# A linear-attention block in one launch: the decayed biases of Q formed on ACT, and all engines in a new order

### What is the reference?

```python
h = layernorm(x)
Q = relu(h @ Wq.T + bq) * decay          # decay = exp(-pos / 512), one number per token
K = relu(h @ Wk.T + bk) * decay
V = h @ Wv.T + bv
KV, Ksum = K.T @ V, K.sum(tokens)        # per head
x = x + ((Q @ KV) / (Q @ Ksum + eps)) @ Wo.T + bo
h = layernorm(x)
x = x + (silu(h @ ternary(W_up).T) * (h @ ternary(W_gate).T)) @ ternary(W_down).T
```

### What does the change do?

GpSimd forms `decayed_b` for K alone; the four tiles for Q are formed by ACT from the same operands, with a semaphore of their own. The lists of GpSimd, ACT, VectorE and TensorE are put into a new order throughout; six of the eighteen warming matmuls go. Cut to the first stage:

```diff
@@ GpSimd
-            def decay_biases(n):
+            def decay_bk():
                 for t in range(T):
-                    last = nc.gpsimd.tensor_scalar(decayed_b[:, t, part(n)], b_all[n], decay[:, t:t + 1], 0.0,
+                    last = nc.gpsimd.tensor_scalar(decayed_b[:, t, part(0)], b_all[0], decay[:, t:t + 1], 0.0,
                                                    ALU.mult, ALU.add)
-                last.then_inc(s_b_decayed, 1)
+                last.then_inc(s_bk_decayed, 1)
...
-            decay_biases(0)
+            decay_bk()
             low_of_weight(0)
             pool.wait_ge(filled, 1)
             rstd_and_shift(0)
-            pool.wait_ge(bqo_in, 16)
-            decay_biases(1)
             low_of_weight(1)
+            x_and_bias(0, 0)
             low_of_k(0, 0)
             low_of_k(1, 0)
             low_of_y(0, 0)
             low_of_y(1, 0)
-            x_and_bias(0, 0)
+            x_and_bias(1, 0)
             low_of_xT(0, 1)
             low_of_xT(1, 1)
             rstd_and_shift(1)
             round_weight(0, wu_raw)
-            x_and_bias(1, 0)
-            low_of_k(0, 1)
             round_weight(1, wg_raw)
+            low_of_y(0, 1)
             rstd2_first(0)
             rstd2_first(1)
-            low_of_y(0, 1)
+            low_of_k(0, 1)
...
@@ ACT
+            def decay_bq():
+                act.wait_ge(cst_in, 16)
+                act.wait_ge(bqo_in, 16)
+                for t in range(T):
+                    last = nc.scalar.mul(decayed_b[:, t, part(1)], b_all[1], decay[:, t:t + 1])
+                last.then_inc(s_bq_decayed, 1)
...
+            high_of_xT0(0)
             high_of_weight(0)
-            high_of_xT0(0)
             high_of_xT0(1)
-            high_of_y(0, 0)
             high_of_weight(1)
+            decay_bq()
             high_of_k(0, 0)
             relu_k(0, 0)
             high_of_k(1, 0)
             relu_k(1, 0)
+            high_of_y(0, 0)
             high_of_y(1, 0)
             sum_abs(0, wu_raw)
-            sum_abs(1, wg_raw)
+            high_of_xT(0, 1)
             copy_ksum(0)
-            high_of_xT(0, 1)
             high_of_xT(1, 1)
             copy_kxT(0, 0)
+            sum_abs(1, wg_raw)
             copy_kxT(1, 0)
...
@@ VectorE
+            low_of_xT0(0)
             norm1_var(0)
-            low_of_xT0(0)
             centre_weight(1)
-            norm1_first(0)
             low_of_xT0(1)
             bias_k(0, 0)
             bias_k(1, 0)
+            norm1_first(0)
+            bias_q(0, 0)
             norm1_first(1)
-            bias_q(0, 0)
             bias_q(1, 0)
             q_times_ksum(0)
...
             norm2(0, 0)
+            bias_q(0, 1)
             norm2(1, 0)
             low_of_y2T(0)
-            bias_q(0, 1)
...
@@ TensorE
-            keep_warm(2)
+            keep_warm(1)
             pe.wait_ge(cst_in, 16)
             turn_x0(0)
+            mean_of_weight(1)
             turn_x0(1)
-            mean_of_weight(1)
             project_k(0, 0)
             project_k(1, 0)
-            keep_warm(3, down_ps[1])
             project_q(0, 0)
             project_q(1, 0)
             pe.wait_ge(filled, 1)
             sum_k(0)
             high_kx(0, 0)
-            sum_scale(0)
             keep_warm(2, down_ps[1])
             low_kx(0, 0)
-            keep_warm(1, down_ps[1])
+            keep_warm(2, down_ps[1])
             high_kx(1, 0)
             low_kx(1, 0)
+            sum_scale(0)
+            project_k(0, 1)
             sum_scale(1)
-            keep_warm(2, down_ps[1])
             sum_kv(0)
-            project_k(0, 1)
...
```

More of the change, by code:

```diff
@@ L240, in preln_block @@
         s_xT0, s_xT_hi, s_xT_lo = sem("xT0_ps"), sem("xT_hi_done"), sem("xT_lo_done")
-        s_b_decayed, s_decayed_rstd = sem("b_decayed"), sem("decayed_rstd_done")
+        s_bk_decayed, s_bq_decayed, s_decayed_rstd = sem("bk_decayed"), sem("bq_decayed"), sem("decayed_rstd_done")
         s_kqps, s_kq = sem("kq_ps"), sem("kq_done")
@@ L485, in _ @@
             round_weight(0, wu_raw)
-            x_and_bias(1, 0)
-            low_of_k(0, 1)
             round_weight(1, wg_raw)
+            low_of_y(0, 1)
             rstd2_first(0)
             rstd2_first(1)
-            low_of_y(0, 1)
+            low_of_k(0, 1)
+            low_of_k(1, 1)
             add_halves_of_k(1)
-            low_of_k(1, 1)
             add_pair_of_k(1)
@@ L496, in _ @@
             low_of_hidden(0, 0)
+            x_and_bias(0, 1)
             low_of_hidden(1, 0)
             rstd_and_shift(2)
+            x_and_bias(1, 1)
+            low_of_hidden(2, 0)
             low_of_xT(0, 2)
-            x_and_bias(0, 1)
-            low_of_hidden(2, 0)
-            x_and_bias(1, 1)
             low_of_xT(1, 2)
@@ L507, in _ @@
             rstd2_of(1)
+            low_of_k(0, 2)
             low_of_hidden(5, 0)
-            low_of_y(1, 2)
-            low_of_k(0, 2)
             add_halves_of_k(2)
@@ L513, in _ @@
             low_of_k(1, 2)
+            low_of_y(1, 2)
             low_of_hidden(7, 0)
+            rstd_and_shift(3)
+            low_of_hidden(0, 1)
+            low_of_hidden(1, 1)
             x_and_bias(0, 2)
-            rstd_and_shift(3)
+            x_and_bias(1, 2)
             low_of_xT(0, 3)
-            x_and_bias(1, 2)
-            low_of_hidden(0, 1)
             low_of_xT(1, 3)
-            low_of_hidden(1, 1)
-            x_and_bias(0, 3)
             low_of_y(0, 3)
-            x_and_bias(1, 3)
             low_of_hidden(2, 1)
@@ L531, in _ @@
             add_pair_of_k(3)
-            low_of_hidden(5, 1)
             low_of_k(1, 3)
             low_of_y(1, 3)
+            low_of_hidden(5, 1)
             low_of_hidden(7, 1)
+            x_and_bias(0, 3)
             low_of_hidden(0, 2)
             low_of_hidden(1, 2)
-            rstd2_of(3)
+            x_and_bias(1, 3)
             low_of_hidden(2, 2)
             low_of_hidden(3, 2)
+            rstd2_of(3)
             low_of_hidden(4, 2)
@@ L690, in _ @@
             high_of_m(0)
+            scales_of_up()
+            norm1(0, 1)
+            high_of_y(0, 1)
+            sign_weight(0, quT)
             high_of_k(0, 1)
+            sign_weight(1, qgT)
+            high_of_k(1, 1)
+            high_of_y2T(0)
             relu_k(0, 1)
[L693 to L699, removed]
             relu_k(1, 1)
@@ L704, in _ @@
             silu_of_up(0, 0)
+            high_of_xT(0, 2)
+            silu_of_up(1, 0)
             copy_ksum(1)
-            silu_of_up(1, 0)
+            high_of_xT(1, 2)
+            silu_of_up(2, 0)
             high_of_hidden(0, 0)
             sign_weight(2, qdT)
-            high_of_xT(0, 2)
-            silu_of_up(2, 0)
             copy_kxT(0, 1)
@@ L713, in _ @@
             high_of_hidden(1, 0)
-            high_of_xT(1, 2)
             silu_of_up(3, 0)
+            silu_of_up(4, 0)
+            scale_of_out()
+            high_of_hidden(2, 0)
             high_of_qz(0, 1)
-            high_of_hidden(2, 0)
             norm1(0, 2)
-            silu_of_up(4, 0)
+            high_of_hidden(3, 0)
             high_of_qz(1, 1)
@@ L722, in _ @@
             norm1(1, 2)
-            scale_of_out()
-            silu_of_up(5, 0)
-            high_of_hidden(3, 0)
             high_of_y(0, 2)
             high_of_hidden(4, 0)
+            silu_of_up(5, 0)
             high_of_y2(0, 1)
-            high_of_hidden(5, 0)
             high_of_y2(1, 1)
             high_of_k(0, 2)
+            relu_k(0, 2)
+            high_of_hidden(5, 0)
             silu_of_up(6, 0)
             high_of_y(1, 2)
-            silu_of_up(7, 0)
-            relu_k(0, 2)
@@ L736, in _ @@
             high_of_k(1, 2)
             relu_k(1, 2)
+            high_of_hidden(6, 0)
+            silu_of_up(7, 0)
+            silu_of_up(0, 1)
+            silu_of_up(1, 1)
             copy_ksum(2)
-            silu_of_up(0, 1)
-            high_of_hidden(6, 0)
             high_of_hidden(7, 0)
-            high_of_xT(0, 3)
-            silu_of_up(1, 1)
+            silu_of_up(2, 1)
+            high_of_hidden(0, 1)
             copy_kxT(0, 2)
             copy_kxT(1, 2)
+            high_of_qz(0, 2)
@@ L746, in _ @@
+            high_of_hidden(1, 1)
+            silu_of_up(3, 1)
             norm1(0, 3)
-            silu_of_up(2, 1)
-            high_of_qz(0, 2)
-            high_of_hidden(0, 1)
             high_of_qz(1, 2)
-            high_of_hidden(1, 1)
+            high_of_m(2)
+            high_of_xT(0, 3)
             high_of_xT(1, 3)
-            high_of_m(2)
+            high_of_hidden(2, 1)
+            high_of_hidden(3, 1)
+            high_of_y(0, 3)
             norm1(1, 3)
-            silu_of_up(3, 1)
@@ L756, in _ @@
-            high_of_y(0, 3)
             silu_of_up(4, 1)
-            high_of_hidden(2, 1)
+            high_of_k(0, 3)
             high_of_y2(0, 2)
+            high_of_y2(1, 2)
             silu_of_up(5, 1)
-            high_of_hidden(3, 1)
```

(239 more changed lines are left out.)

### Where does the old version spend its time?

How to read it: one execution, slowest core, us unless ns; L and a number is a source line. 1 busy time by engine, 2 the same in 40 slices (tenths; PEclk the granted TensorE clock), 3 DMA queues, 4 the chain that set the end, 5 groups by cost and what they waited for, 6 DMA issues and landing times.

```text
span 161.8 us, 2782 instructions
## 1 busy us (share of the span) xinstructions
PE 154.6 (96%) x1006; PEld 113.0 (70%) x1006; DVE 117.4 (73%) x239; ACT 91.6 (57%) x159; POOL 98.5 (61%) x102
## 2 busy tenths in 40 slices
PE   6989899979999999999999999999999999999991
PEld 2679688959776776768678676777778566645780
DVE  0598999999997598838996686379777893336153
ACT  3338976987697904807575238641262564652730
POOL 3699899879329974685956938873041681423700
PEclk9999999999999999999999999999999999999999
DMA  5999980000000000600003000600012024001103
GB/s 160 355 401 423 413 322 6 4 0 0 2 0 6 0 0 0 129 0 4 0 2 130 4 0 0 130 0 4 0 48 82 0 57 79 0 0 72 62 0 130
DMA packets 9373, 12.24 MB, mean 76 GB/s; under 512 B 6672, under 2 KB 6672, under 8 KB 8976
## 3 DMA queue, kind: packets, MB, share of 16 engines
q1 hardware_dynamic: 9360, 12.06, 21.9%
HBM read 8.39 MB, written 2.10 MB: 65 GB/s over the span
## 4 chain that ended last, share of the span: by engine, by line
PE 80%; DVE 12%; POOL 4%; issue 1%; DVEq 1%; ACT 0%; POOLq 0%
PE down L1417 8%; PE gate L1381 8%; PE down L1418 8%; PE up L1381 8%; PE up L1385 8%; PE gate L1385 8%; DVE qz L910 2%; DVE stats L826 2%; PE bank_a L1347 2%; PE down L1443 1%; PE gate L1207 1%; PE bank_b L1364 1%; POOL decayed_b L390 1%; PE bank_b L1360 1%; PE bank_b L1361 1%; PE bank_a L1263 1%
## 5 line engine op out<-in xcount | busy, mean ns | idle before, releaser
L467 POOL TENSOR_TENSOR hid_lo<-hid,hid_hi 128x512 f16<-128x512 f32 x27 | 32.7, 1219 | 37.5 <-ACT hid_hi L654 37.4
L974 DVE SCALAR_TENSOR_TENSOR hid<-silu,hid_scale,gate 128x512 f32<-128x512 f32 x31 | 23.0, 743 | 15.2 <-ACT silu L646 7.8
L646 ACT ACTIVATE silu<-up,up_scale 128x512 f32<-128x512 f32 x32 | 22.0, 686 | 19.9 <-PE up L1385 19.7
L1417 PE MATMUL down<-qdT,hid_hi 128*128 128x256 f16 x120 | 27.9, 273 | 0.0
L1418 PE MATMUL down<-qdT,hid_lo 128*128 128x256 f16 x120 | 27.8, 273 | 0.0
L654 ACT CAST hid_hi<-hid 128x512 f16<-128x512 f32 x31 | 18.9, 616 | 4.4 <-DVE hid L974 2.0
L1417 PEld LDWEIGHTS down<-qdT,hid_hi 128*128 128x128 f16 x120 | 11.7, 98 | 4.0 <-POOL hid_lo L467 0.3
L1418 PEld LDWEIGHTS down<-qdT,hid_lo 128*128 128x128 f16 x120 | 11.8, 98 | 3.3
L841 DVE TENSOR_SCALAR y<-x_all,mv,rstd 128x256 f32<-128x256 f32 x20 | 11.0, 596 | 1.2 <-POOL rstd L401 0.9
L419 POOL TENSOR_TENSOR y_lo<-y,y_hi 128x512 fp32r<-128x512 f32 x8 | 10.8, 1352 | 1.5 <-ACT y_hi L566 1.5
L826 DVE BATCH_NORM_STATS2 stats<-x_all 128x6 f32<-128x256 f32 x32 | 11.4, 412 | 0.1
(11 more groups left out here) (217 smaller groups left out, 391.8 us busy)
## 6 DMA issues: line engine op xcount, KB each, us to landing
xT_raw<-in_xT_dram SPq DMA_DIRECT2D x3, 512.0 KB, 15.2
x_all<-in_x_dram SPq DMA_DIRECT2D x3, 512.0 KB, 15.8
out_dram<-x_all SPq DMA_DIRECT2D x3, 512.0 KB, 2.7
wu_raw<-in_w_up_dram SPq DMA_DIRECT2D x1, 1024.0 KB, 7.1
wg_raw<-in_w_gate_dram SPq DMA_DIRECT2D x1, 1024.0 KB, 9.9
wd_raw<-in_w_down_dram SPq DMA_DIRECT2D x1, 1024.0 KB, 13.4
x_all<-in_x_dram SPq DMA_DIRECT2D x2, 256.0 KB, 4.3
wvo_raw<-in_wvo_dram SPq DMA_DIRECT2D x1, 512.0 KB, 7.9
```

The source lines that it names most:

```text
L467: nc.gpsimd.tensor_tensor(hid_lo[:, i], hid[:, i], hid_hi[:, i], ALU.subtract).then_inc(s_hid_lo, 1)
L646: nc.scalar.activation(silu[:, e % 2], up_ps[e % 2][:], ACT.Silu, scale=up_scale[:]).then_inc(s_silu, 1)
L974: nc.vector.scalar_tensor_tensor(hid[:, e % HID_BUFS], silu[:, e % 2], hid_scale[:], gate_ps[e % 2][:], ALU.mult, ALU.mult).then_inc(s_hid, 1)
L1417: mm(ps, hid_hi[:, e % HID_BUFS, tok], qdT[:, e], start=e == 0 and (own or t % 2 == 0), stop=False, skip_group_check=True)
```

### How fast was the old version?

| What | Value |
|---|---|
| Median of 3 runs | 163.49 us |
| The profiled execution, its time | 163.65 us |
| The profiled execution, its span | 161.8 us |
| TensorE busy in the span | 154.6 us (96%) |
| VectorE, ACT, GpSimd busy | 117.4, 91.6, 98.5 us |
| TensorE busy, 0 to 10 / 10 to 16 / 16 to 25 us | 8.60 / 5.53 / 8.35 us |
| TensorE busy, 25 to 33 / 33 to 45 us | 8.00 / 11.02 us |
| TensorE busy, 45 to 60 / 60 to 80 / 80 to 100 us | 15.00 / 20.00 / 19.92 us |
| TensorE busy, 100 to 152 us | 52.00 us |
| Granted TensorE clock, every stretch | 1.00 |
| Share of the chain that ended last: TensorE, VectorE, GpSimd | 80%, 12%, 4% |

### Faster or slower?

Slower: a run takes 0.93% more time than it did.

The changed kernel took 164.81 us (median of 14 runs, 164.28 to 167.64) beside 163.53 us for the kernel before on the same chips: ratio 1.0093, 95% interval 1.0065 to 1.0121. Nine of its runs lie between 164.28 and 164.84 us and five, at a granted clock of 0.99, between 166.61 and 167.64, so the ratio is above 164.81 / 163.53 = 1.0078. What follows compares profiled executions at clock 1.00: 164.82 us after (span 163.0), 163.65 before (span 161.8).

A forecast was written before the change was run, and what follows sets the result against it. The first 36 us were taken as bound by a relay between VectorE, ACT, GpSimd and TensorE; 0.2 + 0.3 us earlier gave 163.49 - 0.5 = 163.0 us, 8 times in 10 between 162.2 and 163.8 us.

The forecast's parts named there:

- only the first 36 us count: Whole run: after 36 us TensorE leaves no gap until the last output tiles, so only earlier arrivals in the head shorten it.
- the move off GpSimd is worth little by itself: GpSimd ahead of Wq's low part: 1.94 us removed, Q projections some 1.5 us earlier, but little of it stays.
- q times ksum would begin 0.1 to 0.3 us earlier: VectorE in the head: this instruction, at 16.87 us before, begins 0.1 to 0.3 us earlier, behind both normalisations and Q biases.
- the chain from there to qz is as long as before: VectorE from q times ksum to qz: length unchanged, so the turning of qz gains about 0.2 us.
- the second normalisation gives back 0.2 to 0.4 us: VectorE: second pair about 0.75 us instead of 1.69, mostly offset by a 0.87 us Q bias between pairs; 0.2 to 0.4 gained.
- The way to the other side: ACT's 2.1 us sum delays folded KV about 0.6 us, similar packed-part gap: 164.1 us; slower by over 0.2% given 0.19.
- the six warming matmuls taken out are worth nothing: TensorE: the six removed warming matmuls stood in waits and are worth nothing by themselves.

### Why was the prediction wrong?

The prediction was 163.0 us, faster by about 0.5; the measured median is 164.81 us, slower by 1.28. The main cause of the measured outcome is the new place of batch 0's first normalisation on VectorE. Its first pair of tiles was moved from 9.65 us, ahead of the K biases, to 13.02 us, and its second from 12.87 to 15.53 us. GpSimd subtracts low parts of K and y there, and the pairs took 1.80 and 1.86 us. Before, they had taken 0.91 and 1.77 us, and the second had filled a wait for the Q projections. With the new place alone put into the kernel before (and ACT's rounding of the first pair with it), the two pairs took 2.12 and 1.87 us, the stretch from the second K bias to q times ksum 6.32 us for 4.79, and the kernel 166.37 us, part of which is a granted clock of 0.50 after TensorE's waits. With the normalisation of the changed kernel kept in its new place but reading one operand from PSUM, each pair took 0.86 us, that stretch 4.89 us in place of 5.98, and the kernel 163.56 us. This last figure is the median of two groups of runs, 162.53 to 163.02 and 164.11 to 164.61 us. The one trace is of the upper group, and another operation is held in it (the masking of KV, 2.18 us for 0.42). So the cause is shown by the stretch; what the hold costs in the whole time is not known closer than these two groups.

Point by point:

- **That only the first 36 us count** held. The turning of y2 came 1.16 us later and the last output tiles 1.21 us later.
- **That the move off GpSimd is worth little by itself** held. With the Q bias tiles on ACT, in a gap that ACT has there, and everything else as before, the kernel took 163.37 us, ratio 0.9989 (0.9977 to 1.0), because Wq's low part has ACT's high part to wait for. With the tiles back on GpSimd in the changed kernel it took 167.05 us, the masking of KV held there (2.16 us), so nothing shows a loss from the tiles on ACT. The size of the step was off: I forecast the low part at about 11.3 us and the Q projections some 1.5 us earlier; the low part ran from 10.80 to 12.09, and the projections ended 0.84 us earlier (14.97 for 15.81). GpSimd's decayed reciprocal deviation, which stands ahead of the low part, came 0.96 us later (10.65 for 9.69 us) and took back half of the 1.94.
- **That q times ksum would begin 0.1 to 0.3 us earlier** is the step that failed: "VectorE still does both normalisations and both Q biases". I counted the same work at the same price. It began 1.34 us later, at 18.21 us for 16.87, because the work had been put beside GpSimd. From the second K bias on, the stretch took 5.98 us for 4.79 before, and 4.89 us once the hold was taken away; only 0.15 us of the delay stood ahead of it (that bias began at 12.23 for 12.08 us).
- **That the chain from there to qz is as long as before** was off by 0.29 us: qz began 24.36 - 18.21 = 6.15 us after q times ksum, and 22.73 - 16.87 = 5.86 before. One small operation, den, was held (1.16 for 0.20 us beside the low parts of xT), another let go (the negated mean, 0.17 for 0.83).
- **That the second normalisation gives back 0.2 to 0.4 us** held, a little larger: from the turning of qz to the turning of y2 the stretch took 37.26 - 26.25 = 11.01 us, for 36.10 - 24.61 = 11.49 before. Both pairs took 0.73 us, where the second had taken 1.69. So of the 1.63 us by which qz came late, 1.16 were left at the turning of y2. Here the prediction used the very effect that it left out of the first stage.
- **The way to the other side**, a sum of magnitudes on ACT that delays the folded KV, plus a gap in the packed part, would have given 164.1 us. KV's product on TensorE did come late (24.16 us for 21.84), but it is VectorE's chain that qz and the masking wait for, and the packed part lost next to nothing.
- **That the six warming matmuls taken out are worth nothing** stays open: no run puts them back alone. In the run with the new place alone, which keeps all eighteen, TensorE's clock fell to 0.50 even so.

The trace of the kernel before held the answer: the same operation on the same tile sizes took 0.91, 1.77, 0.73 and 1.69 us within 25 us, and the two long ones were those with a GpSimd subtraction beside them.

The Trainium skill, page "SBUF — State Buffer", section "Who interferes with whom", says that a VectorE instruction contends with a GpSimd one when it runs in a two-port mode or, against a GpSimd op that reads SBUF, has two SBUF inputs, and that the later of the two "**fully blocks**". The traces agree on which forms are held. The one-tensor form took 1.86 us and ended 0.15 us behind GpSimd's subtraction; the form with two tensors in SBUF took 1.93 and 2.12 us; with one tensor in PSUM it took 0.86. Which of the two came later the start times do not settle where they lie this close: the held second tile of the first pair has its start at 13.34 us, and the subtraction beside it at 13.38.

### What carries over to other kernels?

An instruction's time belongs to its place: before a VectorE operation that works only in SBUF is moved, look at what GpSimd runs at the new time, and price it there by the same operation's slowest row, not by its mean. Where the place can't be changed, an operand in PSUM takes the operation out of the conflict; here a copy of 128x4 values on ACT (0.17 us) took the two pairs from 1.80 and 1.86 us to 0.86 each. An engine that has been relieved brings nothing so long as the next input of its work comes from elsewhere: GpSimd, free of 1.94 us of work, waited 1.75 us for ACT.

### What did the runs show of the hardware that was not expected?

- The order in which two engines start decides over 1.5 to 1.8 us of one operation: the masking of KV took 0.42 us where it started ahead of GpSimd's rounding of W_up (26.64 against 27.09 us in the changed kernel), and 1.93, 2.16 and 2.18 us in the three runs in which the rounding started first, by as little as 0.06 us.
- The hold works both ways: GpSimd's power of four values per partition took 1.93 us beside VectorE's qz (before, from 22.90 us), and 1.02 us beside VectorE operations that read PSUM (from 8.59 us).
- VectorE's statistics, with one SBUF input, kept their time beside GpSimd: four took 1.34 us beside the low parts of xT (before, from 20.08 us) and 1.40 us at the start (from 6.33 us), where GpSimd was idle until 7.14 us. So did the Q biases, which read PSUM: 0.86 to 0.88 us in every run.
